# Layers 1 and 2 of a four-layer gated cross-attention block, reordered by halves of a batch

### Which function is being tuned?

```python
# layer 1: four heads of 64, queries from the tokens, keys from the context and the tokens,
# then eight linear experts, two of which are weighted by a router
x = x + tanh(g_xattn[1]) * L1_xattn(ctx, layernorm(x), mask, ...)
gates = softmax(xn @ gate_w.T + gate_b); top_gates, top_idx = top_k(gates, 2)
expert_out = einsum('bsh,eoh->bseo', xn, expert_w) + expert_b
x = x + tanh(g_ffn[1]) * (selected(expert_out, top_idx) * top_gates).sum()
# layer 2: cosine attention with 16 heads, then a gated part and product keys
x = x + tanh(g_xattn[2]) * L2_xattn(layernorm(x), ctx, ctx, ...)
mlp = silu(h @ Wg + bg) * (h @ Wu + bu) @ Wd + bd        # 256 -> 1024 -> 256
x = x + tanh(g_ffn[2]) * (mlp + product_key_experts(h))
```

### What was edited?

`middle` is laid out by halves. The norm and the router of layer 1's first half are put beside the heads of the second half's tiles; those of the second half beside the linear experts of the first. The linear experts go half by half, the second half's in twice the density of slots, and the cosine attention of the first half follows its norm while the second half's linear experts are still under way. The gated part takes items in the order (0, 1) of half one, (0, 1) of half two, (2, 3) of half one, (2, 3) of half two, begins beside the last cosine tiles, and the down product of a job comes after the next job's up products. Its up products write the experts' four banks (the ring of two and the two accumulators) in place of the three shared ones, and there are four middle buffers in place of three, for which the key region grows. Normalised tokens ahead of layer 1's router lie in a big weight buffer. Loads of weights are put at other slots.

```diff
@@ -195,13 +195,6 @@
             end = small(Job("router", 4, layer=layer, key=2 * layer + 1, c=c), s)
         return ready, end
 
-    def route(layer, b, at):
-        end = at
-        for i, c in enumerate(chunks_of(b)):
-            s = tokens(2 * layer + 1, c, at + 2 * i)
-            end = max(end, small(Job("router", 4, layer=layer, key=2 * layer + 1, c=c), s))
-        return end
-
     small(Job("load", 2), 0)
     small(Job("context", 4), 1)
     weights("a0", 0, 2)
@@ -214,9 +207,7 @@
         tokens(0, c, f0 + 16 + 4 * i, ("ln1g", "ln1b"), True)
     attend(0, 1, f0 + 32, 3)
 
-    def middle(b, at, layer, first, seam, beside, late, ask=0):
-
-
+    def middle(b, at):
 
         if b == 0:
             weights("a1", at - 10, at - 6)
@@ -229,10 +220,7 @@
                 e = small(Job("keys1", 3, tile=t, b=b), s + k)
             if i == 0:
                 for k in range(2):
-                    small(Job("query1", 4, tile=tiles[k], b=b), max(s + 4, ask) + k)
-        e = max(e, ask + 5)
-        if seam:
-            e = max(e, experts(layer, 1 - b, at, first, first + seam) + 2)
+                    small(Job("query1", 4, tile=tiles[k], b=b), s + 4 + k)
         for i, t in enumerate(tiles):
             at0 = e + 2 * i
             if i > 1:
@@ -245,42 +233,51 @@
                 put(at0 + h + 1, 0.3, job, 3)
                 put(at0 + h + 1, 0.5, job, 4)
             end = small(Job("out1", 2, tile=t, b=b), at0 + 2)
+        one, two = chunks_of(b)
+        weights("f1_0", end - 8, end - 4)
+        weights("f1_1", end - 6, end - 4)
+        weights("f1_2", end, end + 2)
+        weights("f1_3", end + 1, end + 4)
+        small(Job("router", 4, layer=1, key=3, c=one), tokens(3, one, e + 2 * CT + 2))
+        small(Job("router", 4, layer=1, key=3, c=two), tokens(3, two, end))
+        small(Job("keys", 1), end)
+        s = end
         for i in range(4):
-            weights(f"f1_{i}", end - 8 + 2 * i if i < 2 else end + i, end + i + (2 if i > 1 else 0))
-        s = route(1, b, end)
-        small(Job("keys", 1), s)
+            s = small(Job("linear", 4, key=3, item=i, c=one), s)
         for i in range(4):
-            for c in chunks_of(b):
-                s = small(Job("linear", 4, key=3, item=i, c=c, final=i == 3), s)
-        if beside:
-            pace = (s + 2 - end) / (16 * beside + 3)
-            experts(layer, 1 - b, end - 1, first + seam, first + seam + beside, pace)
-        weights("a2", s - 8, s - 4)
+            job = Job("linear", 4, key=3, item=i, c=two)
+            for p in range(4):
+                put(s + 2 * i + p // 2, 1, job, p)
+        weights("a2", s + 2, s + 4)
         small(Job("context2", 4, b=b), s - 6)
-        s = tokens(4, 2 * b, s)
-        tokens(4, 2 * b + 1, s)
+        tokens(4, one, s)
+        tokens(4, two, s + 8)
+        s += 6
         for i, t in enumerate(tiles):
             job = Job("cosine", 10, layer=2, tile=t, b=b)
             for p, (later, rank) in enumerate(((0, 0.4), (1, 0.5), (2, 0.2), (3, 0.1), (3, 0.3), (4, 0.6), (5, 0.05), (5, 0.55),
                                               (6, 0.8), (7, 0.75))):
-                put(s + i + later, rank, job, p)
-            if i % CT == CT - 1:
-                e = tokens(5, t // CT, s + i + 8)
-        small(Job("context3", 4, b=b), s + 9)
-        free, s = s + TPB + 7, e
-        for i in range(MLP_PARTS):
-            for name in [f"m2u_{i}"] + ([f"m2d_{i // 2}"] if i % 2 == 0 else []):
-                weights(name, s - 6, s - 2)
-            for c in chunks_of(b):
-                s = small(Job("mlp", 3, item=i, c=c, key=5), s)
-        if late:
-            experts(layer, 1 - b, free, first + seam + beside, first + seam + beside + late, (s - free) / (16 * late + 3))
-        return s
+                put(s + i + (i // CT) + later, rank, job, p)
+        tokens(5, one, s + CT + 7)
+        tokens(5, two, s + TPB + 8)
+        small(Job("context3", 4, b=b), s + 10)
+        s += CT + 10
+        for n, (i, c) in enumerate(((0, one), (1, one), (0, two), (1, two), (2, one), (3, one), (2, two), (3, two))):
+            job = Job("mlp", 3, item=i, c=c, key=5)
+            for p, (later, rank) in enumerate(((0, 2), (1, 2), (3, 3))):
+                put(s + 2 * n + later, rank, job, p)
+        weights("m2u_0", s - 8, s - 3)
+        weights("m2d_0", s - 6, s - 1)
+        weights("m2u_1", s - 5, s - 1)
+        weights("m2u_2", s + 2, s + 5)
+        weights("m2u_3", s + 6, s + 8)
+        weights("m2d_1", s + 10, s + 11)
+        return s + 18
 
     def product_keys(b, s, pace):
 
-        for name in ("pq", "pd_0"):
-            weights(name, s - 4, s)
+        weights("pq", s - 5, s - 1)
+        weights("pd_0", s - 3, s)
         weights("pd_1", s, s + 4)
         weights("pu", s, s + 4, whole=True)
         for i in range(TPB):
@@ -302,12 +299,12 @@
             e = tokens(6, c, at + i)
         return attend(3, b, e, pace)
 
-    s = middle(0, f1, 0, 0, 0, 0, 0)
-    f2 = experts(0, 1, s, 0 + 0 + 0, EXPERTS + 1, 1.0)
+    s = middle(0, f1)
+    f2 = experts(0, 1, s, 0, EXPERTS + 1)
     s = product_keys(0, s, 13)
     _, s = last_attention(0, s, 2)
-    s = middle(1, max(s, f2) + 4, 3, 0, 0, 0, 0)
-    f3 = experts(3, 0, s, 0 + 0 + 0, EXPERTS, 1.0)
+    s = middle(1, max(s, f2) + 4)
+    f3 = experts(3, 0, s, 0, EXPERTS)
     s = product_keys(1, s, 12)
     ready, _ = last_attention(1, s, 2)
     f4 = experts(3, 1, max(f3, ready), 0, EXPERTS)
@@ -383,7 +380,7 @@
         EXB = sb("EXB", [P, 64 + 256 + 32], F32, keys1_at + 12288)
         RY = sb("RY", [P, 4, 64], F32, keys1_at + 13696)
         ctx_raw = sb("ctx_raw", [KC, B, DC], F32, keys1_at)
-        assert place[0] - keys1_at >= 14720 + 2048
+        place[0] = keys1_at + 16384 + 2048
         keys23_at = place[0]
         sb("keys23", [P, 624])
         KT2 = sb("KT2", [P, 2, 4, KC], F32, keys23_at)
@@ -395,7 +392,7 @@
         kT0 = sb("kT0", [P, 2, B, KC], F32, keys23_at)
         ctxT1 = sb("ctxT1", [P, 2, B * KC], F32, keys23_at + 1248)
         V0 = sb("V0", [KC, B, D], F32, values23_at)
-        KEYS = sb("KEYS", [P, 4, P], F32, keys1_at + 14720)
+        KEYS = sb("KEYS", [P, 4, P], F32, keys1_at + 16384)
         ctxT = [sb("ctxT0", [P, 2, B * KC]), ctxT1, sb("ctxT2", [P, 2, B * KC])]
         rows = sb("rows", [P, len(ROWS), D])
         cols = sb("cols", [P, NCOLS])
@@ -432,7 +429,7 @@
         up_ring, small_banks, ops_ring = Ring(banks[0:2]), Ring(banks[4:7]), Ring(banks[7:8])
         acc = banks[2:4]
         mlp_ring = Ring([(sb(f"M{i}_hi", [P, CTOK], F32R, keys1_at + 4096 * i), sb(f"M{i}_lo", [P, CTOK], F32R, keys1_at + 4096 * i + 2048),
-                          sb(f"M{i}_raw", [P, CTOK], F32, keys1_at + 4096 * i + 2048)) for i in range(3)])
+                          sb(f"M{i}_raw", [P, CTOK], F32, keys1_at + 4096 * i + 2048)) for i in range(4)])
 
         def col(name, i=0, n=P):
             return cols[0:n, COLS[name][0] + i:COLS[name][0] + i + 1]
@@ -607,7 +604,8 @@
                 j.x = [x_at[t] for t in tiles_of(j.c)]
                 j.ln, j.eps, j.pow = ln_ring.take(), raised("tokens_eps"), raised("rstd_pow")
             elif p == 1:
-                j.xn, j.normal = p_ring.take(), raised("tokens_normal")
+                j.xn, j.normal = (big_ring if j.key == 3 else p_ring).take(), raised("tokens_normal")
+                j.xn_words = j.xn.it[3] if j.key == 3 else j.xn.it
                 for t in tiles_of(j.c):
                     x_seen[t] = j.normal
                 if j.second:
@@ -980,12 +978,15 @@
                     j.xt, j.w = xt_at[j.c], W[f"m2u_{j.item}"]
                     j.ps, j.up, j.hs, j.silu, j.prod, j.hi, j.lo = [], [], [], [], [], [], []
                     j.region = at["keys1_region"] + at["scratch"]
-                for _ in range(2):
-                    j.ps.append(small_banks.take())
+                assert at["summing"] is None
+                for n in range(2):
+                    j.ps.append(up_ring.take() if p == 0 else Hold(acc[n], acc_free[n]))
                     j.up.append(raised("mlp_up_done"))
                 j.hs.append(mlp_ring.take())
                 j.silu.append(raised("mlp_silu"))
                 j.prod.append(raised("mlp_product"))
+                if p == 1:
+                    acc_free[0], acc_free[1] = [j.silu[1]], [j.prod[1]]
                 j.ps[2 * p].until(j.silu[p])
                 j.ps[2 * p + 1].until(j.prod[p])
                 j.hi.append(raised("mlp_hi"))
@@ -1267,7 +1268,7 @@
                         for k in range(KD):
                             wait_free(j.ps[k])
                             for i in range(CT):
-                                m = turn(j.ps[k].it[:, i * P:(i + 1) * P], j.xn.it[:, i * D + k * P:i * D + (k + 1) * P])
+                                m = turn(j.ps[k].it[:, i * P:(i + 1) * P], j.xn_words[:, i * D + k * P:i * D + (k + 1) * P])
                             m.then_inc(j.turned[k][0], 1)
 
```

(2 more changed lines are left out.)

### What does the profiler show before the change?

One profiled execution on the slowest core, in us unless ns is written; L12 is line 12 of the kernel. 1 busy time (PEld: TensorE's weight loads), 2 busy tenths in 40 slices (PEclk: granted clock), 3 DMA queues, 4 the chain that ended last, 5 costly groups with the idle time before them and its releaser, 6 DMA issues.

```text
span 3159.9 us, 44655 instructions
## 1 busy us (share of the span) xinstructions
PE 2814.8 (89%) x16824; PEld 2373.9 (75%) x16824; DVE 1942.2 (61%) x4541; ACT 1313.1 (42%) x2160; POOL 186.7 (6%) x234
## 2 busy tenths in 40 slices
PE   5999999687876799999998787868999999999999
PEld 4788898565665688888886565646787888889998
DVE  5555434577665498878454775664788885543443
ACT  3466455454032334343443542222433334545554
POOL 1000000200022000000101100130000000000000
PEclk9899999799797999999998987879999999999999
DMA  2000112000000101101110000011100011011111
GB/s 86 27 27 28 54 41 72 1 1 18 14 31 14 67 27 41 41 27 47 34 39 1 14 1 20 5 38 40 55 33 27 27 43 38 14 63 42 44 54 41
DMA packets 33807, 105.87 MB, mean 34 GB/s; under 512 B 4220, under 2 KB 8931, under 8 KB 33213
## 3 DMA queue, kind: packets, MB, share of 16 engines
q1 hardware_dynamic: 33597, 103.02, 9.7%
HBM read 100.91 MB, written 2.10 MB: 33 GB/s over the span
## 4 chain that ended last, share of the span: by engine, by line
PE 69%; DVE 21%; issue 4%; ACT 3%; POOL 1%; SPq 0%; DMA 0%; DVEq 0%; POOLq 0%; ACTq 0%
PE wide L1100 10%; PE wide L1101 10%; PE wide L1102 10%; PE wide L1515 10%; PE bank L1100 5%; PE bank L1115 5%; PE bank L1101 5%; PE bank L1102 5%; DVE tiny L2182 2%; PE wide L1412 2%; DVE P L2426 2%; DVE MASK L2427 2%; DVE P L2435 1%; DVE MASK L2433 1%; PE bank L1600 1%
## 5 line engine op out<-in xcount | busy, mean ns | idle before, releaser
L1835 ACT ACTIVATE H_raw<-wide,cols 128x512 f32<-128x512 f32 x544 | 373.8, 689 | 863.4 <-PE wide L1102 862.5
L1515 PE MATMUL wide<-W_raw,H_raw 128*128 128x256 f32 x2176 | 521.1, 383 | 21.8 <-DVE X L2297 21.8
L1100 PE MATMUL wide<-XT_hi,W_hi 128*128 128x512 f32 x1088 | 477.8, 439 | 4.5 <-ACT H_raw L1835 2.2
L1515 PEld LDWEIGHTS wide<-W_raw,H_raw 128*128 128x128 f32 x2176 | 412.0, 191 | 87.2 <-issue 25.2
L1101 PE MATMUL wide<-XT_lo,W_hi 128*128 128x512 f32 x1088 | 431.7, 397 | 0.0
L1102 PE MATMUL wide<-XT_hi,W_lo 128*128 128x512 f32 x1088 | 429.8, 395 | 0.0
L2290 DVE TENSOR_TENSOR H_lo<-H_raw,H_hi 128x512 fp32r<-128x512 f32 x272 | 188.5, 693 | 242.6 <-ACT H_hi L1838 240.9
L1100 PE MATMUL wide<-W_hi,H_hi 128*128 128x256 f32 x1088 | 312.2, 287 | 2.9 <-DVE X L2297 2.9
L1101 PE MATMUL wide<-W_lo,H_hi 128*128 128x256 f32 x1088 | 311.6, 286 | 0.0
L1102 PE MATMUL wide<-W_hi,H_lo 128*128 128x256 f32 x1088 | 311.6, 286 | 0.0
L2032 DVE TENSOR_TENSOR W_lo<-W_raw,W_hi 128x1024 fp32r<-128x1024 f32 x102 | 124.9, 1224 | 192.6 <-ACT W_hi L1662 191.9
(11 more groups left out here) (287 smaller groups left out, 5056.0 us busy)
## 6 DMA issues: line engine op xcount, KB each, us to landing
W_raw<-in_blocks SPq DMA_DIRECT2D x136, 512.0 KB, 3.5
V_raw<-in_blocks SPq DMA_DIRECT2D x37, 512.0 KB, 4.4
X<-in_x SPq DMA_DIRECT2D x4, 512.0 KB, 6.8
V_whole<-in_up_embed SPq DMA_DIRECT2D x2, 1024.0 KB, 5.6
out<-X SPq DMA_DIRECT2D x4, 512.0 KB, 4.1
P<-in_ctxw SPq DMA_DIRECT2D x5, 256.0 KB, 4.1
rows<-in_rows SPq DMA_DIRECT2D x1, 1024.0 KB, 5.0
P<-in_ctxw SPq DMA_DIRECT2D x5, 128.0 KB, 5.1
```

The lines of the kernel that those rows point to most:

```text
L1100: e.matmul(out, lh, rh, start=first, stop=False, skip_group_check=True)
L1515: m = e.matmul(out, raw[:, i * P:(i + 1) * P], j.wd[f // 4].hold.it[2][:, f % 4 * D:(f % 4 + 1) * D], start=f == 0 and i % 2 == 0, stop=f ...
L1835: e.activation(raw[:, :], j.ups[p].it[:, :], ACT.Gelu, bias=bias).then_inc(j.gelu[p][0], 1)
```

### How long did it take before?

| | |
|---|---|
| time, median of 3 (lowest to highest) | 3162.78 us (3157.09 to 3168.63) |
| profiled execution: time, span | 3161.75 us, 3159.9 us |
| TensorE busy | 2814.8 us, 89% |
| VectorE busy | 1942.2 us, 61% |
| ScalarE busy | 1313.1 us, 42% |
| mean granted TensorE clock | 0.94 |

### Did it help?

Change in run time: -3.7%.

The changed kernel takes 3046.55 us (3044.92 to 3051.41) against 3163.55 us before in the same comparison: a ratio of 0.9631, 95% interval 0.9616 to 0.9647, 117 us less.

A forecast was written before the change was run, and what follows sets the result against it. TensorE's queue was taken to set the length of both passages through layers 1 and 2. Savings of about 42 us less 5 left some 37 a passage, twice about 74, giving 3089 us, range 3058 to 3127.

The forecast's parts named there:

- The second and third terms: Per passage, 12 of 12.7 us idle go after the cosine tiles, 10 of 17.5 for low words and weights' high words.
- the first term: Per passage, 6 to 10 us idle go at the routers and their neighbours, and 6 of 8.6 after the linear experts.
- the waits at the seams: TensorE's idle around routers, after linear experts and after cosine attention shrinks; token waits are 25.4 us in the first passage.
- The waits ahead of the down products: In the gated part, 10 of 17.5 us per passage for low words and weights' high words go.
- The gap behind the cosine tiles: Of 12.7 us idle after the cosine tiles, with the issue wait, 12 go per passage.
- The clock: Granted clock coming back from 0.50 around the routers and 0.64 after the cosine attention gives about 6 us per passage.
- What the queues give back: In-order VectorE and ScalarE queues, with router steps between softmaxes and halves' steps mixed, cost 5 us per passage.
- The feared case: Router and norm steps between softmaxes delay VectorE, weights come late: 12 us more per passage, 3187 us; slower: chance 0.06.

### Why the forecast had the side right and the gain too small

**The main cause.** TensorE's queue sets the length of the two passages through layers 1 and 2. In the first the change took away 37.5 us of TensorE's idle time (99.5 to 62.0 us) and 13 us of its busy time for the same products (353.9 to 340.8 us), while the granted clock rose from 0.88 to 0.92; the second is alike, 37.5 and 13 us, with the clock up from 0.86 to 0.91. Twice 50.6 us makes 101 of the 110 us between the two profiles. The largest part is the gated part: with that alone put back the kernel took 3116.9 us against 3046.6, 70 us more, and 55 of those are the place of the down product, since moving only it back behind its own up products gave 3101.2 us and 20 us more idle time in each passage. With the routers, the linear experts and the norm ahead of layer 2's attention put back the kernel took 3097.2 us, 51 us more.

The forecast's sum for one passage, beside what the first passage shows between the two profiles:

| us a passage | forecast | measured |
|---|---|---|
| idle, routers to last cosine product | 12 to 16 | 17.5 |
| idle behind the cosine tiles | 12 | 3.6 |
| idle ahead of the down products | 10 | 18.9 |
| idle given back, in the heads | -5 | -2.4 |
| busy time, from the clock | 6 | 13.1 |
| sum | about 37 | 50.6 |

The second and third terms failed in opposite directions and nearly cancel. What is left of the 14 us a passage is the clock (7), the first term (3) and the price in the heads (3).

**That the waits at the seams shrink, and that TensorE's queue is what counts: right.** The token waits of the first passage fell from 25.4 to 6.7 us under their own name, and TensorE was idle for 62.0 us in it instead of 99.5.

**The waits ahead of the down products: mis-sized, the largest error.** The forecast listed 10.0 us for low words and 7.5 for weights' high words, and let 10 of the 17.5 us go. The runs showed one mechanism under several names: eight jobs a passage, each with a wait of 2.5 us between its last up product and its first down product. The profile put four to the low words (10.0), three to high words in one weight buffer (7.5) and one to another (2.5), according to which ended last. All of it stands ahead of one line, as the groups by line and shape show, 700 to 1200 us (busy, mean ns, then idle time before and its releasers), before and after:

```profile
L1100 PE MATMUL bank<-V_hi,M_hi 128*128 128x256 f32 x64 | 21.3, 333 | 20.0 <-DVE M_lo L2320 10.0 <-ACT V_hi L1662 7.5 <-ACT W_hi L1662 2.5
```

```profile
L1101 PE MATMUL bank<-V_hi,M_hi 128*128 128x256 f32 x64 | 18.1, 283 | 1.1 <-issue 1.1
```

Of the 20.0 us 1.1 are left, because a job of work now lies in the gap. The down products themselves also became shorter, from 333 to 283 ns in this group and from 62.7 to 54.4 us over all three groups of them (the precise product is three matmuls), which is 8 of the 13 us of busy time in the table. With only the down product moved back, 27 us a passage were lost: 20 of idle time, the rest busy time and a wait just behind the passage; the three groups took 65.5 us there. So the term of 10 us a passage should have been 19 to 20, and the move is worth 27 with the busy time that goes with it.

**The gap behind the cosine tiles: mis-sized, the other way.** The forecast let 12 us go. Idle time from the last cosine product to the first low words of the gated part did fall, from 16.9 us of 32.3 to 6.2 of 19.2, but these are not the same work: now the gated part of the first half begins there, and the token wait of the second half comes behind it. TensorE's waits at this seam in the order of time (start, busy us, then the idle time in brackets), before and after:

```profile
967.60 0.55 PE L1100 MATMUL bank<-V_hi,OT_hi 128*128 128x256 f32 x1 [6.31 <-issue]
973.23 1.97 PE L1115 MATMUL bank<-ident,P 128*128 128x128 f32 x8 [0.39 <-DVE P L1903]
985.37 1.97 PE L1115 MATMUL bank<-ident,P 128*128 128x128 f32 x8 [10.17 <-DVE P L1903]
```

```profile
948.17 0.55 PE L1101 MATMUL bank<-V_hi,OT_hi 128*128 128x256 f32 x1 [6.22 <-issue]
971.06 0.66 PE L1116 MATMUL bank<-ident,P 128*128 128x128 f32 x4 [3.41 <-DVE P L1904]
973.95 1.11 PE L1116 MATMUL bank<-ident,P 128*128 128x128 f32 x4 [2.23 <-DVE X L2327]
976.52 0.77 PE L1101 MATMUL wide<-XT_hi,V_hi 128*128 128x512 f32 x1 [1.46 <-ACT XT_hi L1711]
```

That is 16.9 us before and 13.3 after (17.2 and 13.3 in the second passage), so 3.6 us went where 12 were forecast. Of the wait of 10.2 us, 7.1 came back in three pieces. The issue wait (6.3 and 6.2 us) stayed: it is VectorE's chain behind the last tile, and only what overlaps it changed. The forecast had also read its window wrong: the 12.7 idle microseconds it took for this gap are the token wait of 10.2 and the first of the eight waits of 2.5 us, and not the issue wait.

**The clock: mis-sized, 6 us a passage where it was 13.** The forecast took the clock of two short stretches, 0.50 and 0.64, and priced only part of them. The busy time of the same products fell by 13.1 and 13.2 us. That idle time holds the clock down, with the same work around it, was shown by itself: the kernel before, with its longest gaps filled by products that nobody reads, was 21 us faster (3142.2 against 3163.3), and the granted clock around the routers rose from 0.51 to 0.79. This is what the Trainium skill says in TensorE: Matmul & The Clock Gate, section "HAM oscillation — how this bites in real kernels": waits between groups of products (there for transfers, here for VectorE) put the array back to its low clock, and the next group starts there. The trace agrees, with the routers' 27 busy microseconds of 41.5 at a clock of 0.51.

**Routers, linear experts and the norm behind them: nearly right in waits.** The forecast gave them 12 to 16 us of waits a passage and a share of the clock's 6. Between the profiles 17.5 us of idle time went there. The run with them put back lost 25 us a passage, of which 17 and 16 us were idle time and the rest mostly busy time. Of the 25, the place of the first half's router beside the heads is 10: with that router alone behind the heads the kernel took 3067.5 us, 21 more.

**What the queues give back: paid, and smaller than feared.** From the first to the last softmax copy of the heads took 146.6 us before and 157.5 after, with the first half's router between them. Of those 11 us, 2.4 are idle time and the rest is busy time, the router's own products among it. The feared case, where the router beside the softmaxes costs more than it saves, is refuted by the 21 us that its place beside the heads brings.

**Outside the passages the forecast had no term.** There 9 us went between the profiles, among them a wait of 3.2 us just behind each gated part, for the low words of the product keys' first weight. The last 7 us of the 117 are the difference between the two profiled executions and the medians.

**Not a cause:** the four banks that the up products were moved to. With them on the three shared banks the kernel took 3048.7 us, the same within the measurement. The fourth middle buffer alone brings nothing that shows either: it was there when the gated part was put back, and the eight waits were those of before.

What stays open is how the 16 us between the whole gated part (70) and the down product's place (55) split among its earlier start, the item order and the slots of its weights. These were not tried one by one. How the busy time splits among the parts is open too: against the changed kernel it rose by 12 and 2 us in the two passages with the gated part back, and by 12 and 6 with the routers and linear experts back, while the idle times of the two passages agree within 1 us.

### What carries over to other kernels?

Waits of equal length that recur once per job are likely one mechanism, whatever releaser each is put down to: add them up by the instruction that waits, and try a job of independent work in the gap, which here removed nearly all of them (20.0 us to 1.1 a passage). Where TensorE sets the pace and its granted clock sags in a stretch, count the busy time at the low clock beside the idle time (here 13 us came with 37 a passage). When order changes, end both windows at the same work: a gap that looks closed can have moved behind work that was pulled ahead of it. In this kernel a chain of small steps on VectorE was cheap beside heads that keep TensorE at work, even if it lengthened them.

### What did the runs show of the hardware?

More work made the kernel faster: 200 products that nobody reads, put where TensorE would have waited, took 21.1 us off 3163 (ratio 0.9928, 0.9904 to 0.9953), with the granted clock of the stretch around the routers at 0.79 instead of 0.51. The router's own products became shorter by it: the 16 of one kind (inputs gate_lo and XT_hi) took 354 ns each in both passages before, and with the fillers 253 ns in the first passage and 304 in the second (medians).
